# V's bias moved from VectorE to ScalarE, with a new order of the opening and of every queue, in an eight-core decoder-layer kernel

## The edit

- `add_bias` leaves VectorE's division and becomes a ScalarE step a00..a13, an activation with the bias as its per-partition operand. It waits for the division's multiplication; the `o` units still wait for all four of an entry.
- SP loads ctx and wk of entry 0 in two pieces each (`PIECES`), ctx first, x behind all of them, then bk, ctx of entry 1, wq, bq, wv, then mask, gates and scale, V's bias, rows, wo. `first_keys` waits once for each piece.
- The mask has a semaphore and a POOL step of its own.
- POOL's index loads become steps with slots, where each had stood behind the leaves of load j - 2. Loads 2 to 9 move from slots 7, 13, 19, 25, 31, 37, 43, 49 to 4, 15, 19, 19, 28, 36, 45, 47.
- `ORDER` and all three tables are new.

```diff
@@ -67,30 +67,32 @@
 EARLY = 5
 DOWN = 2
 DOWNS = 5
-X_AFTER = 1
+PIECES = 2
 WARM = 3
 
 ORDER = (
-    "k00 k01 k02 k03 hs0 hs1 q0 q1 q2 k10 k11 v00 q3 k12 v01 k13 s00 s01 s02 v02 s03 pv00 pv01 s04 v10 s05 "
-    "pv02 v11 pv03 s10 v12 s11 o0 s12 pv10 s13 pv11 s14 s15 xn0 pv12 pv13 f0 f1 o1 f2 d0 f3 d1 f4 d2 xn1 d3 d4").split()
-ACT_AT = {"code0": 3, "code1": 5, "norm": 5, "k00": 11, "k01": 11, "k02": 12, "hs0": 12, "k03": 12, "hs1": 12,
-    "code2": 15, "q0": 17, "q1": 17, "k10": 20, "code3": 21, "q2": 22, "code4": 22, "v00": 24, "tanh": 24, "k11": 24,
-    "q3": 25, "k12": 25, "v01": 28, "code5": 28, "k13": 28, "s00": 28, "s01": 28, "code6": 28, "s02": 29, "v02": 30,
-    "s03": 31, "code7": 31, "s04": 33, "v10": 37, "s05": 37, "v11": 38, "s10": 39, "code8": 39, "v12": 39, "s11": 41,
...
-DVE_AT = {"stats": 2, "offset": 2, "clip00": 17, "clip01": 17, "clip02": 18, "clip03": 20, "pv00": 20, "pv01": 20,
-    "clip04": 20, "pv02": 22, "clip05": 22, "clip10": 24, "pv03": 25, "clip11": 26, "ln00": 27, "ln01": 27,
-    "clip12": 27, "ln02": 27, "ln03": 27, "pv10": 27, "clip13": 27, "ln04": 27, "ln05": 27, "pv11": 27, "clip14": 27,
-    "clip15": 28, "pv12": 29, "pv13": 29, "f0": 30, "ln10": 31, "ln11": 31, "f1": 31, "ln12": 31, "ln13": 32,
-    "ln14": 32, "ln15": 32, "f2": 32, "f3": 32, "f4": 33, "hid0": 35, "hid1": 36, "hid2": 37, "hid3": 38, "hid4": 39,
...
-POOL_AT = {"root": 9, "consts": 22, "affine": 36, "beta0": 36, "beta1": 36, "ln00": 38, "ln01": 38, "ln02": 38,
+    "k00 k01 k02 k03 hs0 hs1 k10 k11 q0 q1 q2 q3 v00 s00 k12 s01 v01 k13 s02 v02 s03 pv00 pv01 s04 v10 s05 "
+    "pv02 v11 s10 pv03 v12 s11 o0 s12 pv10 s13 pv11 s14 s15 xn0 pv12 pv13 f0 f1 o1 f2 d0 f3 d1 f4 d2 xn1 d3 d4").split()
+ACT_AT = {"code0": 4, "code1": 4, "k00": 12, "k01": 12, "norm": 12, "k02": 12, "hs0": 12, "k03": 14, "hs1": 14,
+    "k10": 15, "code2": 15, "k11": 16, "q0": 18, "code3": 18, "q1": 18, "q2": 18, "q3": 19, "code4": 20, "s00": 20,
+    "v00": 20, "tanh": 20, "k12": 24, "s01": 25, "v01": 27, "s02": 27, "code5": 27, "k13": 27, "v02": 28, "s03": 28,
+    "code6": 29, "s04": 30, "a00": 31, "v10": 32, "a01": 33, "s05": 33, "v11": 38, "s10": 38, "code7": 38, "a02": 38,
+    "v12": 38, "a03": 38, "code8": 38, "s11": 38, "s12": 39, "s13": 40, "s14": 40, "s15": 40, "xn0": 41, "a10": 41,
+    "a11": 41, "a12": 45, "a13": 45, "f0": 45, "f1": 45, "code9": 45, "code10": 45, "f2": 48, "f3": 51, "f4": 51,
...
+DVE_AT = {"stats": 4, "offset": 4, "clip00": 11, "clip01": 14, "clip02": 15, "clip03": 17, "pv00": 17, "clip04": 18,
+    "pv01": 18, "clip05": 20, "pv02": 20, "pv03": 21, "clip10": 21, "clip11": 23, "ln00": 24, "ln01": 24, "ln02": 24,
+    "clip12": 24, "ln03": 24, "ln04": 24, "pv10": 24, "clip13": 24, "ln05": 24, "pv11": 24, "clip14": 25,
+    "clip15": 25, "pv12": 26, "pv13": 26, "f0": 27, "ln10": 29, "ln11": 29, "f1": 29, "ln12": 29, "ln13": 30,
+    "ln14": 30, "f2": 30, "ln15": 30, "f3": 30, "f4": 32, "hid0": 34, "hid1": 35, "hid2": 36, "hid3": 37, "hid4": 38,
...
+POOL_AT = {"load2": 4, "root": 14, "load3": 15, "load4": 19, "mask": 19, "load5": 19, "affine": 27, "beta0": 27,
+    "load6": 28, "consts": 35, "beta1": 35, "ln00": 35, "ln01": 35, "ln02": 35, "ln03": 36, "ln04": 36, "ln05": 36,
+    "load7": 36, "ln06": 36, "ln10": 40, "ln11": 40, "ln12": 40, "ln13": 42, "ln14": 42, "ln15": 42, "ln16": 42,
+    "load8": 45, "load9": 47}
@@ -257,7 +259,8 @@
         x_loaded = sem("x_loaded")
-        piece_loaded = [sem(f"piece_loaded{k}") for k in range(KT)]
+        piece_loaded = [sem(f"piece_loaded{i}") for i in range(PIECES)]
+        mask_loaded = sem("mask_loaded")
...
@@ -405,31 +415,33 @@
 
+                def piece(i):
+                    return slice(i * KT // PIECES, (i + 1) * KT // PIECES)
+
                 sp.dma_start(lut[:, 0:LUT], ins["lut"]).then_inc(lut_loaded, 16)
-                for k in range(KT):
-                    sp.dma_start(wk[:, k, :], ins["wk"][:, k, :]).then_inc(piece_loaded[k], 16)
-                    sp.dma_start(ctx[0][:, k, :], ins["ctx"][0][:, k, :]).then_inc(piece_loaded[k], 16)
-                    if k == X_AFTER:
-                        sp.dma_start(x[:], ins["x"].rearrange("(b s) h -> s b h", b=B)).then_inc(x_loaded, 16)
+                sp.dma_start(ctx[0][:, piece(0), :], ins["ctx"][0][:, piece(0), :]).then_inc(piece_loaded[0], 16)
+                sp.dma_start(wk[:, piece(0), :], ins["wk"][:, piece(0), :]).then_inc(piece_loaded[0], 16)
+                sp.dma_start(ctx[0][:, piece(1), :], ins["ctx"][0][:, piece(1), :]).then_inc(piece_loaded[1], 16)
+                sp.dma_start(wk[:, piece(1), :], ins["wk"][:, piece(1), :]).then_inc(piece_loaded[1], 16)
+                sp.dma_start(x[:], ins["x"].rearrange("(b s) h -> s b h", b=B)).then_inc(x_loaded, 16)
+                sp.dma_start(bk[:], ins["bk"]).then_inc(bk_loaded, 16)
+                sp.dma_start(ctx[1], ins["ctx"][1]).then_inc(ctx1_loaded, 16)
                 sp.dma_start(wq, ins["wq"]).then_inc(w_loaded["wq"], 16)
-                sp.dma_start(bk[:], ins["bk"]).then_inc(bk_loaded, 16)
                 sp.dma_start(bq[:], ins["bq"]).then_inc(bq_loaded, 16)
-                sp.dma_start(ctx[1], ins["ctx"][1]).then_inc(ctx1_loaded, 16)
                 sp.dma_start(wv, ins["wv"]).then_inc(w_loaded["wv"], 16)
+                sp.dma_start(mask[:], ins["mask"]).then_inc(mask_loaded, 16)
+                for tile, name in ((gates[:, 0:1], "g_xattn"), (gates[:, 1:2], "g_ffn"), (res[:, 0:1], "res")):
+                    sp.dma_start(tile, ins[name]).then_inc(consts_loaded, 16)
                 for second in range(2):
                     for pair in range(2):
                         sp.dma_start(bv[half_of(second), 2 * pair:2 * pair + 2], ins["bv"][half_of(pair), second::2],
-                                     allow_slow_non_contiguous=True).then_inc(bv_loaded, 16)
-                for tile, name in ((mask[:], "mask"), (gates[:, 0:1], "g_xattn"), (gates[:, 1:2], "g_ffn"),
-                                   (res[:, 0:1], "res")):
-                    sp.dma_start(tile, ins[name]).then_inc(consts_loaded, 16)
+                             allow_slow_non_contiguous=True).then_inc(bv_loaded, 16)
                 for tile, name in ((gamma, "gamma"), (beta, "beta"), (bo, "bo")):
                     sp.dma_start(tile[:], ins[name]).then_inc(rows_loaded, 16)
                 for second in range(2):
                     for pair in range(2):
                         sp.dma_start(wo[half_of(second), 2 * pair:2 * pair + 2, :], ins["wo"][half_of(pair), second::2, :])\
                             .then_inc(w_loaded["wo"], 16)
-
...
@@ -464,11 +476,13 @@
                         for k in range(KT - 1):
-                            pe.wait_ge(piece_loaded[k], 16 * 2)
+                            if k * PIECES % KT == 0:
+                                pe.wait_ge(piece_loaded[k * PIECES // KT], 16 * 2)
                             for tile in range(KT):
                                 nc.tensor.matmul(bank[bank_of(f"k0{tile}")][:, 0:T], wk[:, k, tile_of(tile)],
                                                  ctx[0][:, k, :], start=(k == 0), stop=False)
-                        pe.wait_ge(piece_loaded[KT - 1], 16 * 2)
+                        if (KT - 1) * PIECES % KT == 0:
+                            pe.wait_ge(piece_loaded[PIECES - 1], 16 * 2)
...
@@ -687,6 +701,14 @@
 
+                def add_bias(b, g):
+
+                    emptied(act, f"pv{b}{g}")
+                    if b == 0 and g == 0:
+                        act.wait_ge(bv_loaded, 16 * 4)
+                    nc.scalar.activation(att_t[b][:, g, :], att_t[b][:, g, :], ACT.Identity, bias=bv[:, g:g + 1])\
+                        .then_inc(att_done, 1)
+
...
@@ -817,14 +838,6 @@
 
-                def add_bias(b, g):
-
-                    emptied(dve, f"pv{b}{g}")
-                    if b == 0 and g == 0:
-                        dve.wait_ge(bv_loaded, 16 * 4)
-                    nc.vector.tensor_tensor(att_t[b][:, g, :], att_t[b][:, g, :], bv[:, g:g + 1].broadcast_to([P, S]),
-                                            ALU.add).then_inc(att_done, 1)
-
...
@@ -832,13 +845,9 @@
                     dve.wait_ge(inverted, u + 1)
-                    if g > 0:
-                        add_bias(b, g - 1)
                     nc.vector.scalar_tensor_tensor(att_t[b][:, g, :], from_[:, 0:S], 1.0 / (1.0 + EPS_PROBS),
                                                    inv_den[:, u % 2, :], ALU.mult, ALU.mult)\
                         .then_inc(freed[bank_of(f"pv{b}{g}")], 1)
-                    if g == NG - 1:
-                        add_bias(b, g)
...
@@ -997,10 +1006,14 @@
 
+                def bias_of_mask():
+
+                    pool.wait_ge(mask_loaded, 16)
+                    nc.gpsimd.tensor_scalar(mask_bias[:], mask[:], 0.5, -MASKED, ALU.is_le, ALU.mult).then_inc(mask_done, 1)
+
                 def constants():
 
```

(22 more changed lines are left out.)

2 lines of the change are left out of this document (removed), and 9 rows, old and new, of tables (ACT_AT, DVE_AT).

## The program it belongs to

```
x = x + tanh(g_xattn) * xattn(layernorm(x), ctx, mask)
x = x + tanh(g_ffn)   * ffn(layernorm(x))

xattn: q = hs Wq' + bq;  k = ctx Wk' + bk;  v = ctx Wv' + bv        (16 heads of 32)
       probs = softmax(clip(q k' / sqrt(32), +-50), masked keys at -50)
       delta = clip(residual_scale, 0, 0.3) * ((probs v) Wo' + bo)
       return layernorm(delta) * gamma + beta
ffn:   gate, up, down weights = lut[index], index 0..15, a table of 16 floats
       return (silu(x gate') * (x up')) down'                        (inner width 1376)
```

## The kernel as it stood

| | us |
|---|---|
| median of 2 runs | 185.63 (185.31 and 185.95) |
| the profiled execution | 187.13 |
| its span, core 0 (the slowest) | 185.3 |
| spans of the eight cores | 179.7 to 185.3 |
| busy PE / DVE / POOL / ACT | 160.2 / 143.9 / 120.7 / 117.4 |
| chain that ended last, share of the span | PE 43%, DMA 14%, DVE 13%, ACT 10%, POOL 10% |

### Its profile

The page is one execution under the profiler, slowest core; times in us unless marked ns, Lnnn a source line. Parts: engine busy times, 40 slices in busy tenths (PEclk is TensorE's granted clock), DMA queues, the critical chain, the costliest instruction groups (busy, mean ns, idle before and its releaser), DMA issues.

```text
span 185.3 us, 2805 instructions; the slowest of 8 cores (179.7 to 185.3 us)
## 1 busy us (share of the span) xinstructions
PE 160.2 (86%) x1062; PEld 107.3 (58%) x1062; DVE 143.9 (78%) x149; ACT 117.4 (63%) x158; POOL 120.7 (65%) x103
## 2 busy tenths in 40 slices
PE   7792955998997798984979958999999999999991
PEld 3351534963645457634623547994768878777760
DVE  5024394563999997899899296997999999999933
ACT  3502999849998939960670394786576779970100
POOL 4557499989956915992678283344779799991000
PEclk9999795799999799997885885599999999999999
DMA  3999998964015000330002400000240030000003
GB/s 69 148 219 309 272 295 162 217 123 66 0 10 107 0 0 4 52 66 0 0 4 35 78 4 0 4 0 0 26 88 4 0 42 2 0 5 0 0 0 99
DMA packets 5969, 11.63 MB, mean 63 GB/s; under 512 B 2051, under 2 KB 2819, under 8 KB 5700
## 3 DMA queue, kind: packets, MB, share of 16 engines
q1 hardware_dynamic: 4516, 7.19, 14.9%
q0 software_dynamic: 1440, 4.26, 14.5%
HBM read 15.25 MB, written 0.46 MB: 85 GB/s over the span
## 4 chain that ended last, share of the span: by engine, by line
PE 43%; DMA 14%; DVE 13%; ACT 10%; POOL 10%; issue 6%; SPq 1%; DVEq 0%; POOLq 0%
PE bank_pair L595 15%; PE bank_pair L610 8%; DMA idx<-in_idx 8%; DMA x<-in_x 7%; POOL ring L961 6%; ACT ring L632 5%; PE bank_pair L554 5%; DVE expanded_to L808 4%; PE bank_pair L541 3%; PE bank_pair L521 3%; PE bank_pair L450 3%; DVE prob L740 2%; POOL expanded_to L961 2%; PE bank_pair L565 2%; ACT bank_pair L677 2%
## 5 line engine op out<-in xcount | busy, mean ns | idle before, releaser
L808 DVE COPY_PREDICATED expanded_to<-code,ring 128x2048 f32<-128x2048 uint8 (+2 forms) x36 | 81.3, 2259 | 17.6 <-POOL ring L961 14.0
L961 POOL TENSOR_SCALAR ring<-ring,slope,height 128x2048 f32<-128x2048 f32 (+3 forms) x40 | 68.8, 1727 | 26.4 <-ACT ring L632 26.4
L632 ACT ACTIVATE ring<-idx,corner 128x1024 f32<-128x1024 uint16 (+1 forms) x72 | 72.8, 1060 | 14.2 <-DMA idx<-in_idx 7.2
L961 POOL TENSOR_SCALAR expanded_to<-idx,pair_step,pair_base 128x2048 f32<-128x2048 uint16 (+3 forms) x20 | 34.4, 1722 | 9.6 <-DMA idx<-in_idx 6.7
L450 PE MATMUL bank_pair<-expanded_to 128*125 128x512 f32 (+1 forms) x80 | 33.8, 572 | 0.4 <-ACT expanded_to L669 0.3
L595 PEld LDWEIGHTS bank_pair<-hs_t,expanded_to 128*128 128x128 f32 (+1 forms) x176 | 27.2, 188 | 5.5 <-issue 4.4
L595 PE MATMUL bank_pair<-hs_t,expanded_to 128*128 128x112 f32 (+2 forms) x176 | 28.8, 317 | 0.0
L640 ACT ACTIVATE code<-idx 128x1024 int32<-128x1024 uint16 (+2 forms) x18 | 16.9, 940 | 11.4 <-DVE expanded_to L818 6.6
L450 PEld LDWEIGHTS bank_pair<-expanded_to 128*125 128x125 f32 (+1 forms) x80 | 15.2, 196 | 15.2 <-issue 10.2
L818 DVE COPY_PREDICATED expanded_to<-code,expanded_to 128x1024 f32<-128x1024 uint8 (+2 forms) x18 | 21.7, 1204 | 0.3
L677 ACT ACTIVATE bank_pair<-bank_pair,mask_bias 125x448 f32<-125x448 f32 x24 | 13.5, 607 | 12.0 <-PE bank_pair L521 12.0
(11 more groups left out here) (91 smaller groups left out, 136.5 us busy)
## 6 DMA issues: line engine op xcount, KB each, us to landing
idx<-in_idx POOLq DMA_DIRECT2D x7, 512.0 KB, 6.1
expanded_to<-in_wk SPq DMA_DIRECT2D x4, 256.0 KB, 9.0
expanded_to<-in_wq SPq DMA_DIRECT2D x1, 1024.0 KB, 15.4
expanded_to<-in_wv SPq DMA_DIRECT2D x1, 1024.0 KB, 16.9
wo<-in_wo SPq DMA_DIRECT2D x4, 256.0 KB, 10.5
expanded_to<-in_ctx SPq DMA_DIRECT2D x4, 187.5 KB, 11.0
expanded_to<-in_ctx SPq DMA_DIRECT2D x1, 750.0 KB, 15.0
x<-in_x SPq DMA_DIRECT2D x1, 448.0 KB, 12.1
```

Source lines behind the costliest of these rows:

```text
L632: nc.scalar.activation(leaf_of(load, leaf)[:, offset(n):offset(n) + width(n)], chunk_idx(n), ACT.Abs, scale=0.5, bias=corner[:, COLUMN[lea ...
L808: nc.vector.copy_predicated(both_halves(n), choice.unsqueeze(1).broadcast_to([P, 2, width(n)]), both_leaves(n, ("mid", "out")[level])).the ...
L961: nc.gpsimd.tensor_scalar(leaf_of(load, leaf), from_, times, plus, ALU.mult, ALU.add).then_inc(leaf_done, 1)
```

## Forecast, written ahead of the run

DVE and PE together were taken to bound the tail, the attention's handshake before it. PE's -4.3 (opening), -5.0 (adds), +1.0 (ScalarE) gave 8.3 us, cut by DVE's picks to 5.3: 185.63 - 5.3 = 180.3 us, range 176.0 to 187.0.

## Measured

The kernel now needs 2.6% less time.

The changed kernel takes **180.94 us** (median of 11 runs) where the kernel before takes 186.0 us (10 runs) beside it: a ratio of 0.9735, with an interval of 0.9698 to 0.9772. The forecast was 180.3 us, or 5.3 us less; 5.1 us less were measured. That the total is so close is luck: two misses cancel, since the opening came out about 5.8 us later than forecast and the stretch behind it 6.6 us shorter. Some executions of either kernel take 197 to 201 us, with the cores of one die longer at a lower granted clock, and every ratio here leaves such executions out.

What follows compares the result with a forecast made beforehand.

Steps and rivals of the forecast that it cites:

- The adds leave VectorE: Attention: DVE loses eight adds, 8.3 us, of which 5.0 us lie on the chain of waits.
- ScalarE's steps: Attention: eight bias activations of 0.35 us each, 2.8 us in all, cost 1.0 us on the path (-0.3 to 3.5).
- the gain is turned into waits: Rival, chance 0.23: ScalarE's queue, blocked by bias steps, delays exponentials and folds; about 184 us.
- The opening: Start to first scores: PE finishes s02 at about 58.5 instead of 62.8 us, -4.3; DVE +1.1 us.
- index load 3: Opening: lands at 41 us (38 to 44); as main cause of rival Slower (0.08), beyond 45 us no faster.
- a stall of 2.8 us at clip00: Opening, DVE: clip00 waits for exponentials standing behind load 3's folds and codes, 2.8 us (0 to 6).
- That is covered: Opening: the later root delays chunk 1's picks some 4 us, hidden because DVE next waits for chunk 2's leaves, no later.
- The middle: From s02's end to xn1: adds -5.0 us and ScalarE's steps +1.0 us, with xn1 at 129.1 us.
- The tail: After xn1: two high picks, 1.3 and 2.5 us, now follow the attention; DVE bounds, so the end moves only 5.3 us.
- the tail keeps up: Rival, chance 0.15: DVE does the two picks in its idle time and the full 8.3 us arrive; 177.3 us.
- Starved index queue: Rival, chance 0.06: SP's larger pieces delay the first index load up to 5 us; the gain is gone, 185.6 us.
- Table load: Rival, chance 0.03: the bias activation brings a table load of 1.28 us each way; 187 us or more.

Runs made afterwards that it cites:

- e2: The kernel before with V's bias left out altogether, so its output lacks it: 180.08 us, ratio 0.9698.
- e7: The kernel before with the adds still on VectorE but reading their large input from PSUM: ratio 0.9824, from two runs.
- e6: The changed kernel with V's bias left out, neither VectorE adds nor ScalarE steps: 180.51 us, ratio 0.9734.
- e1: The kernel before with only V's bias adds moved to ScalarE, in the old orders: 182.39 us, ratio 0.9857.
- e12: The kernel before with ScalarE adds, the last add of entry 0 one slot earlier, before s11's exponentials: 184.38 us, ratio 0.9677, on another chip.
- e4: The changed kernel with the first norm's offset computed by POOL behind its root instead of by VectorE: 177.32 us, ratio 0.9562.
- e9: The changed kernel without the high picks of chunks 11 and 12, leaving some weights unmade: ratio 0.9592 to the kernel before, on another chip.
- e8: The changed kernel with the first loads of before (four pieces, wk first, x after the second pair): 181.08 us, ratio 0.975.
- e10: The kernel before without the high picks of chunks 11 and 12: ratio 1.0014, on another chip.

## Afterwards

### Why the prediction was right, and where it was wrong

**The adds leave VectorE: right.** No add is left on DVE, the 2.95 us gap of PE is gone, and e2 prices them at 5.6 us where the sum had 5.0. e7 shows for the long durations the cause that the earlier trace rows only suggested; with short adds on DVE (e7) 3.3 of the 5.6 us came back.

**ScalarE's steps: mechanism right, size off.** They were taken at 0.35 us each and 1.0 us on the path; each takes 386 ns and e6 finds 0.0 on the path. The rival *the gain is turned into waits* fell here, but it is real: in the old orders (e1) the same eight steps cost (0.9857 - 0.9698) x 185.94 = 3.0 us, within the 3.5 that I had given it. As they stand, a good place for these steps is what the new orders bring: without any add they are no better than the old (0.9734 and 0.9698), with VectorE's adds neither (0.9985 and 1). They are not needed for it, since e12 finds such a place in the old orders, and with the offset on POOL (e4, 0.9562) they are worth more than that.

**The opening: wrong, and this is the step that failed.** The forecast had s02 done 4.3 us earlier than before; it was done at 64.3 instead of 62.8 us. Two terms were named as limits, index load 3 landing at 41 us and a stall of 2.8 us at clip00. Neither was it: the fold on load 3 never waits, and the stall is 1.72 us. The term that was missing is the offset: I moved the root behind POOL's leaves and counted what DVE waits *for* it, which was right (5.80 us idle), and said "That is covered", but did not ask what runs beside the DVE instruction that follows. I had read the very effect on the adds in the earlier trace rows, and took it for a property of the adds. It is 4.68 to 4.69 us on every core. e4 takes it away, and DVE's wait for the root with it, and gives 3.2 us; what each of the two is worth alone wasn't separated. "Chunk 2's leaves are what DVE waits for next" would have covered some 4 us of delay, not 9 (chunk 1's picks began at 23.4 us before and at 32.78 after). And those leaves do come later, against "they come no later": load 1's folds no longer stand behind the normalised rows on ScalarE, but five of load 2's do, and chunk 2's first pick is at 41.84 us for 34.50. The clock, which stands at its lower level around and behind PE's 10.03 us without work, was not in the sum either; it takes 1.9 us of PE.

**The middle: too small.** 70.6 us were forecast from s02's end to xn1 (129.1 - 58.5), 64.0 measured. The 5.0 and the 1.0 were idle or waiting time; the sum had no term for PE's busy time, and that is the term that was missing: it fell by 7.85 us for the same matmuls as the granted clock rose from 0.84 to 0.95. That this belongs to the adds and not to the orders is seen in part: first exponential to xn1 falls from 76.5 us to 70.4 when only the adds go (e2), 6.1 where 5.0 of waits were known. That a removed wait gives back more than itself, through the clock, is seen between e1 and e12: one wait of 1.92 us less, 4.2 us less busy time of PE. How much of the change's 7.85 us comes from which wait, and how much is work that the late opening pushed ahead of s02, wasn't tested. With xn1 at 128.3 us against a forecast of 129.1, the two misses had cancelled.

**The tail: size right, cause open.** I had xn1 8.3 us earlier and the end 5.3, so 3.0 us to be lost; 3.4 were. The reason given was two more picks behind the attention, with DVE as the bound. e9 takes 2.6 us of picks out and the tail keeps its length, but DVE lost the time to waits for PE and for ScalarE's code, so that reason is neither confirmed nor refuted. PE's three waits for the silu products (2.3 us) are where most of it goes, and DVE has no idle time ahead of them; whether the sum of its picks is the bound, or the position of single picks ahead of those products, stays open. The rival *the tail keeps up* fell with the same number.

**The other rivals.** Index load 3: no wait, fell. Starved index queue: e8, no effect. Table load: two loads before, two after, 1.28 us each.

### What to carry to other kernels

When a step is moved, look at what runs beside each of its instructions in the new place, not only at what it waits for: a 0.16 us instruction became 4.68 us next to another engine's, and shows as busy time, not as a wait. A duration far above that of its like in the same view is a sign of such a collision, and every other instruction with such operands has to be suspected of it, not only the one where it was seen: here an add of 128x112 and an offset of 112x2, both with two inputs in SBUF. For the add, an input in PSUM (0.27 us) or another engine (0.39 us) avoided it, for the offset another engine (0.49 us). A small step given to another in-order engine costs little by itself and half of the gain if one of its slots is one too late (3.0 of 5.6 us here), so place it by when its input is done. A wait of TensorE can cost more than its own length, so compare its busy time and granted clock by stage, and not only the waits.

### What was not expected of the hardware

A VectorE instruction on 112x2 elements took 4.68 us, through two POOL instructions of 2.04 and 2.05 us, with a DMA issue of POOL (0.60 us) between them; POOL's second one began while VectorE's was still waiting. On none of the eight cores was the one that waited served between the two. With one input in PSUM the same kind of add ran at 0.27 us in the middle of POOL's instructions. And chips differ in what the kernel before takes, 185.45 and 185.94 us on two and 191.16 us on a third. There the granted clock in the last stage of the old order was 0.94 to 0.97 (e10), where it is 1.00 in the earlier trace rows, and that stage took 44.5 to 45.9 us for 43.3.
